# Scaling quotients of half 0 in a PSUM bank, five banks for layer 1, and other orders in three steps of a two-layer transformer kernel

### What does this kernel compute?

```python
x = x + xattn0(layernorm(x), ctx)
x = x + ffn0(layernorm(x))
x = x + xattn1(layernorm(x), ctx, ctx, pos, mask)   # rotary, 8 groups of 4 heads
x = x + ffn1(layernorm(x))

def ffn1(x):                                  # 4 streams of 128 values
    x_norm = x * rsqrt(mean(x * x) + eps)
    Z = (x_norm @ W_res.T + base) / 0.1       # 4 x 4 for each token
    u = v = 0
    for _ in range(50):
        u = -logsumexp(Z + v[None, :], axis=-1)
        v = -logsumexp(Z + u[:, None], axis=-2)
    H_res = (1 - g) * I + g * exp(Z + u[:, None] + v[None, :])
    H_pre, H_post = softmax(...), softmax(...)
    y = einsum(x_streams, H_pre) @ W_branch
    return H_res @ x_streams + y * H_post
```

### What does the change do?

The quotients and logarithms of half 0 (`fac0`, `lse0`) lie in bank 3 of `ring` instead of in SBUF. Layer 1 therefore turns through the five other banks after its first step, and several waits of TensorE name other events. The quiet steps do 8 iterations each and the last step 10, where it was 9 and 5. The step BRIDGE, the last step and the final output products are ordered otherwise, with the final tiles in the order 0, 2, 1, 3. In the mixing, tile 7 is summed on GpSimd in SBUF, where it was summed on TensorE. The diff is cut to its core; the rest of it renames the arguments that pass these banks and orders.

```diff
-DVE_TILES, PE_TILES, POOL_TILE = (4, 5), (0, 1, 2, 3, 6, 7), 7
+DVE_TILES, PE_TILES, POOL_TILE = (4, 5), (0, 1, 2, 3, 6), 7
+FINAL_TILES = (0, 2, 1, 3)
+FIVE_BANKS, FIVE = (4, 5, 0, 1, 2), 2
-BRIDGE, QUIET_STEPS, PER_STEP, LAST_STEP = 9, 5, 9, 5
-HALF0_START, HALF0_ROUND = 5, 6 * PER_STEP + 3
+BRIDGE, QUIET_STEPS, PER_STEP, LAST_STEP = 9, 5, 8, 10
+HALF0_START, HALF0_OPS, HALF0_ROUND = 5, 6 * PER_STEP, 6 * PER_STEP + 1
-        def bank(s, j):
-            return ring[:, (15 * (s % 2) + j) % RING, :]
+        def bank(banks, j):
+            return ring[:, FIVE_BANKS[j % 5] if banks == FIVE else (15 * banks + j) % RING, :]
+        fac0 = ring[:, 3, 0:2 * HT * STREAMS].rearrange("p (a t n) -> p a t n", a=2, t=HT)
+        lse0 = ring[:, 3, 2 * HT * STREAMS:4 * HT * STREAMS].rearrange("p (a t n) -> p a t n", a=2, t=HT)
...
             # TensorE, project_qk: the key product, then query product i
-                        if previous is not None:
+                        if five is not None:
+                            pe.wait_ge(a["vt_out"], five + 1)
+                        elif previous is not None:
                             pe.wait_ge(a["o_split"], previous + GH)
-                    if previous is not None and i >= 1:
+                    if five is not None:
+                        pe.wait_ge(a["o_split"], previous + i + 1)
+                    elif previous is not None and i >= 1:
                         pe.wait_ge(a["o_split"], previous + i)
             # TensorE, step: value transposes, output products, probabilities times values
+                    if five and not last:
+                        pe.wait_ge(a["qk_read"], s * 5 + 6)
-                        pe.wait_ge(a["qk_read"], s * 5 + 5 + i + 1)
+                        pe.wait_ge(a["qk_read"], s * 5 + 5 + i + (2 if five else 1))
-                    pe.wait_ge(a["o_added"], s * 4 - 4 + 2)
+                    pe.wait_ge(a["o_added"], s * 4 - 4 + (3 if five and not last else 2))
+                if last and layer_of(a):
+                    pe.wait_ge(a["o_added"], s * 4 - 4 + 3)
+                    project_out(a, last_bank(3), 3)
...
             # VectorE, scale_half0
                     if n % 3 == 0:
                         over_other = over_cols if side else over_rows
-                        dve.tensor_tensor(t, k, over_other(fac[:, 1 - side, first_half]), ALU.mult).then_inc(half0_order, 1)
+                        dve.tensor_tensor(t, k, over_other(fac0[:, 1 - side]), ALU.mult).then_inc(half0_order, 1)
                     elif n % 3 == 1:
-                        dve.tensor_reduce(red[:, side, first_half], turned(t) if side else t, AX.X, ALU.add).then_inc(half0_order, 1)
+                        src = k if restarted and n == 1 else t
+                        dve.tensor_reduce(red[:, side, first_half], turned(src) if side else src, AX.X, ALU.add).then_inc(half0_order, 1)
                     else:
-                        dve.reciprocal(fac[:, side, first_half], red[:, side, first_half]).then_inc(half0_order, 1)
+                        dve.reciprocal(fac0[:, side], red[:, side, first_half]).then_inc(half0_order, 1)
...
             # VectorE, a quiet step's output additions
-                    for i, (start, count) in enumerate(((27, 1), (28, 8), (36, 8), (44, 6))):
-                        add_out(a, s, h, st.h_prev, (i,))
-                        scale(start, count)
-                o_low(50, 1)
+                    for i in range(HT):
+                        add_out(a, s, r, st.h_prev, (i,))
+                        scale(4 if i else 3)
+                for i in range(QUADS):
+                    o_low(i)
+                    scale(1)
...
             # GpSimd, the mixing of tile 7
+            def add_term(n, j):
+                pool.wait_ge(pool_mixed, n + 1)
+                pool.tensor_tensor(x[:, POOL_TILE, :], x[:, POOL_TILE, :], rot[:, j, :], ALU.add).then_inc(pool_mixed, 1)
```

More of the change, by code:

```diff
@@ L75, in step_of_layer1 @@
     w = 0 if like < 2 else s - 1
-    return Step(s=s, parity=like % 2, h=half_in_layer1(like), h_prev=half_in_layer1(like - 1), h_next=half_in_layer1(like + 1),
+    return Step(s=s, parity=like % 2, banks=FIVE if like else 0, h=half_in_layer1(like), h_prev=half_in_layer1(like - 1), h_next=half_in_layer1(like + 1),
                 n=w + L1_SET, n_next=(0 if like < 1 else s) + L1_SET, o=w + GROUPS, o_prev=(0 if like <= 2 else s - 2) + GROUPS,
@@ L224, in layer_of, with last_bank, final_bank @@
             return 1 if a is att[1] else 0
-        def bank(s, j):
-            return ring[:, (15 * (s % 2) + j) % RING, :]
+        def bank(banks, j):
+            return ring[:, FIVE_BANKS[j % 5] if banks == FIVE else (15 * banks + j) % RING, :]
+        def last_bank(i):
+            return ring[:, (0, 1, 4, 4)[i], :]
+        def final_bank(i):
+            return ring[:, (5, 1, 0, 2)[i], :]
         def turn_bank(m, t):
@@ L285, in o_view, with pv_bank @@
             return o[:].rearrange("p h (f i q) -> p i f h q", f=2, i=QUADS)[:, i]
-        def pv_bank(s, i):
-            return bank(s, 11 + i).rearrange("p (f h q) -> p f h q", f=2, h=GH)
+        def pv_bank(banks, i):
+            return bank(banks, 11 + i).rearrange("p (f h q) -> p f h q", f=2, h=GH)
         table_rows = rot[:].rearrange("p a n -> p (a n)").rearrange("p (t n) -> p t n", n=2 * P)
@@ L471, in _ @@
             reload_wo(2 * GROUPS - 3, GROUPS - 2)
-            for t in (0, 1, 2, 3, 4, 6, 5, 7):
-                if t in DVE_TILES:
+            for t in (0, 1, 2, 3, 4, 6, 7, 5):
+                if t == POOL_TILE:
+                    sp.wait_ge(pool_mixed, STREAMS + 1)
+                elif t in DVE_TILES:
                     sp.wait_ge(mixed, STREAMS * STREAMS * (DVE_TILES.index(t) + 1))
@@ L508, in norm_turn, with project_qk @@
                     last.then_inc(zt_ready, 1)
-            def project_qk(a, h, dst_of, new_set=None, previous=None, prologue=False, products=range(GH + 1), before_last=None):
+            def project_qk(a, h, dst_of, new_set=None, previous=None, prologue=False, products=range(GH + 1), before_last=None,
+                           five=None):
                 if new_set is not None and not prologue:
@@ L555, in step @@
             def step(a, st, first=False, last=False, bridge=False):
-                s, h = st.s, st.parity
+                s, h, r = st.s, st.parity, st.banks
+                five = r == FIVE
                 tables_too = first and not layer_of(a)
@@ L618, in step, with previous_outputs @@
-                if not first:
+                if not first:
+                    def previous_outputs():
+                        pe.wait_ge(a["o_split"], s * 4)
+                        if st.new_o or last:
+                            pe.wait_ge(wo_hi_done, st.o_prev + 1)
+                            pe.wait_ge(wo_lo_done, st.o_prev + 1)
+                if last and layer_of(a):
+                    previous_outputs()
+                    project_out(a, last_bank(0), 0)
+                    project_out(a, last_bank(1), 1)
+                    turn_values()
+                    project_out(a, last_bank(2), 2)
+                elif last:
+                    previous_outputs()
+                    project_out(a, bank(r, 7), 0)
+                    project_out(a, bank(r, 8), 1)
+                    turn_values()
+                    project_out(a, bank(r, 9), 2)
+                    project_out(a, bank(r, 10), 3)
+                elif bridge:
+                    previous_outputs()
+                    bridge_halves(a, st, turn_values)
+                elif first:
+                    project_qk(a, st.h_next, lambda j: bank(r, j), new_set=(st.n_next if st.fresh_next else None),
+                               products=qk_order(first, layer_of(a)))
+                else:
+                    project_qk(a, st.h_next, lambda j: bank(r, j), new_set=(st.n_next if st.fresh_next else None),
+                               previous=s * 4 - 4, five=(s if five else None))
@@ L619, in step @@
                     turn_values()
[L620 to L624, removed]
+                    previous_outputs()
                     for i in range(HT):
-                        pe.wait_ge(a["qk_read"], s * 5 + 5 + i + 1)
-                        project_out(a, lambda j: bank(h, j), (i,))
-                elif last:
-                    project_out(a, lambda j: bank(h, j), (2, 3))
+                        pe.wait_ge(a["qk_read"], s * 5 + 5 + i + (2 if five else 1))
+                        project_out(a, bank(r, 7 + i), i)
@@ L652, in step, with bridge_halves @@
                                     mm.then_inc(a["pv_ready"], 1)
-            def bridge_halves(a, st):
-                s, h = st.s, st.parity
-                def queries(i):
[L659 to L667, removed]
+                if last and layer_of(a):
+                    pe.wait_ge(a["o_added"], s * 4 - 4 + 3)
+                    project_out(a, last_bank(3), 3)
```

(247 more changed lines are left out.)

353 lines of the change are left out of this document (162 added, 191 removed).

### Where does the old version spend its time?

How to read it: one execution, slowest core, us unless ns; L and a number is a source line. 1 busy time by engine, 2 the same in 40 slices (tenths; PEclk the granted TensorE clock), 3 DMA queues, 4 the chain that set the end, 5 groups by cost and what they waited for, 6 DMA issues and landing times.

```text
span 1276.0 us, 20163 instructions
## 1 busy us (share of the span) xinstructions
PE 1158.0 (91%) x7072; PEld 908.8 (71%) x7072; DVE 828.2 (65%) x2096; ACT 546.0 (43%) x924; POOL 590.9 (46%) x374
## 2 busy tenths in 40 slices
PE   6999999999999999999899999999897779876763
PEld 4788888888888887777678888887676667755521
DVE  6654545454544444756665555556399999996997
ACT  4524243333333333325545555553444446432672
POOL 4623131313131312506878888887585577550001
PEclk9999999999999999999999999999898889888886
DMA  8120202020202020102122222222022220100001
GB/s 280 34 84 1 83 0 82 0 82 0 82 0 82 2 73 9 59 1 84 42 84 83 83 84 83 82 83 83 1 83 83 83 83 30 46 0 1 1 17 50
DMA packets 59114, 70.94 MB, mean 56 GB/s; under 512 B 7088, under 2 KB 31280, under 8 KB 59056
## 3 DMA queue, kind: packets, MB, share of 16 engines
q1 hardware_dynamic: 58096, 69.11, 17.1%
q0 software_dynamic: 384, 1.05, 0.4%
q10 hardware_dynamic: 576, 0.02, 0.0%
HBM read 68.07 MB, written 2.10 MB: 55 GB/s over the span
## 4 chain that ended last, share of the span: by engine, by line
PE 65%; DVE 18%; issue 6%; POOL 4%; ACT 4%; DMA 1%; SPq 1%; DVEq 0%; ACTq 0%; POOLq 0%
PE ring L488 19%; PE ring L489 18%; PE ring L490 18%; DVE sink_t L1474 5%; PE scores L572 4%; PE ring L649 3%; DVE fac L1478 2%; POOL rot L1236 2%; DVE red L1476 2%; DVE fac L1879 1%; DVE red L1878 1%; DVE sink_t L1876 1%; POOL q L1239 1%; PE ring L586 1%; DVE o_lo L1610 1%
## 5 line engine op out<-in xcount | busy, mean ns | idle before, releaser
L488 PE MATMUL ring<-z_hi,wq_hi 128*128 128x512 f32 x512 | 201.1, 393 | 3.5 <-DVE z_lo L1428 1.9
L489 PE MATMUL ring<-z_lo,wq_hi 128*128 128x512 f32 x512 | 200.0, 391 | 0.0
L490 PE MATMUL ring<-z_hi,wq_lo 128*128 128x512 f32 x512 | 199.9, 390 | 0.0
L488 PE MATMUL ring<-wo_hi,o_hi 128*128 128x512 f32 x496 | 197.3, 398 | 2.9 <-DVE o_lo L1610 2.0
L490 PE MATMUL ring<-wo_hi,o_lo 128*128 128x512 f32 x496 | 194.1, 391 | 0.0
L489 PE MATMUL ring<-wo_lo,o_hi 128*128 128x512 f32 x496 | 193.8, 391 | 0.0
L1252 POOL TENSOR_TENSOR probs<-probs,row_inv_sb 128x512 f32<-128x512 f32 x64 | 66.0, 1052 | 265.4 <-DVE row_inv_sb L1584 265.4
L1446 DVE TENSOR_TENSOR x<-ring,x 128x512 f32<-128x512 f32 x128 | 87.2, 682 | 136.5 <-PE ring L490 135.0
L1212 POOL TENSOR_TENSOR wq_lo<-wq_raw,wq_hi 128x2048 fp32r<-128x2048 f32 x23 | 106.1, 4611 | 75.4 <-ACT wq_hi L912 75.4
L1212 POOL TENSOR_TENSOR wo_lo<-wo_raw,wo_hi 128x2048 fp32r<-128x2048 f32 x22 | 101.0, 4589 | 63.8 <-ACT wo_hi L912 63.8
L1023 ACT ACTIVATE o_hi<-ring 128x512 fp32r<-128x512 f32 x128 | 65.7, 599 | 140.0 <-PE ring L649 140.0
(11 more groups left out here) (314 smaller groups left out, 2332.7 us busy)
## 6 DMA issues: line engine op xcount, KB each, us to landing
wq_raw<-in_wq SPq DMA_DIRECT2D x23, 1024.0 KB, 5.6
wo_raw<-in_wo SPq DMA_DIRECT2D x22, 1024.0 KB, 5.2
wk_raw<-in_wk SPq DMA_DIRECT2D x15, 256.0 KB, 5.4
wv_raw<-in_wv SPq DMA_DIRECT2D x15, 256.0 KB, 4.9
wk_raw<-in_wkv SPq DMA_DIRECT2D x8, 256.0 KB, 5.6
wv_raw<-in_wkv SPq DMA_DIRECT2D x8, 256.0 KB, 2.7
out_x<-x SPq DMA_DIRECT2D x8, 256.0 KB, 2.2
rot<-in_ctx_t SPq DMA_DIRECT2D x4, 256.0 KB, 7.3
```

Of the source, the lines that this page charges most:

```text
L488: pe.matmul(dst, hi_a[c], hi_b[c], start=(c == 0), stop=False)
L489: pe.matmul(dst, hi_a[c], lo_b[c], start=False, stop=False)
L490: last = pe.matmul(dst, lo_a[c], hi_b[c], start=False, stop=stop and c == n - 1)
```

### What were the times without the change?

| | before |
|---|---|
| time, median of three runs | 1278.53 us |
| profiled execution, its own time | 1277.81 us |
| its span in the profile | 1276.0 us |
| granted TensorE clock, mean | 0.958 |
| TensorE busy | 1158.0 us (91%) |
| VectorE busy | 828.2 us (65%) |
| ScalarE busy | 546.0 us (43%) |
| GpSimd busy | 590.9 us (46%) |

### What did the forecast say?

VectorE was taken to set the pace of the five quiet steps, and TensorE after the change. From 1278.5 us, 46 us for these steps and 3 us for the rest gave 1229.5 us, 8 in 10 between 1219 and 1243.

### Did it help?

The edit saved 4.8% of the run time.

The changed kernel takes 1217.86 us (median of four runs, 1214.33 to 1218.99), against 1278.38 us for the kernel before on the same chip: a ratio of 0.9524, 95% interval 0.9501 to 0.9546, so 60.5 us faster. Forecast were 1229.5 us with a range of 1219 to 1243. The direction was right, and the gain was 11.6 us larger than forecast, just outside the range.

The account below looks back on a forecast made before the run.

Parts of the forecast that it names:

- The five steps after BRIDGE: Five quiet steps: each falls from 40.7 us to TensorE's pace plus small waits, about 31.5 us, gaining 5 x 9.2 = 46 us.
- VectorE's work: In a quiet step: VectorE's busy time falls from 39.19 us to near 28 us, below TensorE's 30.8 us.
- The five banks: In the steps before the quiet ones: they keep their pace with five banks, whose readers are done well before.
- The step that failed: Last step, BRIDGE and mixing together: 3 us gained, with 30 more small operations mostly beside TensorE's final products.
- the term for the side orders: The 3 us of gain estimated for the last step, BRIDGE and the mixing together.
- The strongest counter-case: Multiplies with a PSUM operand still wait for GpSimd; fuller last step and layer 1 bank waits give about 1290 us; slower 0.03.

### Why the prediction named the right cause and missed the time

**The main cause.** Before the change, VectorE set the pace of the five steps in which it scales half 0's matrices: it multiplied two tiles that both lay in SBUF, and a multiply that started inside a GpSimd instruction with two tensor operands, such as a weight split, ended within 0.15 us of that instruction's end. 100 multiplies took 75.9 us, single ones up to 3.86 us where the median was 0.23 us. With the quotients in a PSUM bank, 95 of them take 20.4 us and the longest 0.22 us. With the quotients alone put back into SBUF the kernel took 1254.61 us instead of 1217.86, so with the rest of the change in place this one part brings 36.8 of the 60.5 us. With them in SBUF but GpSimd's wide weight splits cut to a thirty-second, it took 1220.7 us: it is the overlap with GpSimd that costs, not SBUF as such.

The Trainium skill, page "SBUF — State Buffer", section "Who interferes with whom", says that a VectorE instruction with two SBUF inputs contends with a GpSimd instruction that reads SBUF, and that the loser blocks fully rather than slowing down. The traces agree for the splits: with the quotients in SBUF a multiply of 3.46 us ended 0.09 us after the weight split that it had started in. They do not show it for every GpSimd instruction: one multiply that started inside a `tensor_scalar` of GpSimd ended 0.81 us before it (the rows stand in the last section).

**The five steps after BRIDGE, forecast to gain 46 us, gained 40.9.** (BRIDGE is the attention step just before them.) The mechanism was right: VectorE fell below TensorE's time, and the clock in these steps rose from 0.93 to 0.99. From the first value product after BRIDGE to that of the last step the time fell from 201.54 to 160.67 us, 8.2 us a step where 9.2 us was forecast. With the quotients in SBUF and all else changed the five took 195.21 us, so 34.5 us of the gain hang on the place of the quotients and 6.3 us on the rest, the one iteration less in each step among it. The forecast took one step's 9.2 us for all five. Four of them bear it out: from value product to value product they went from 40.8 to 31.8 us on average, 9.0 us each. The first gained only 4.9 us, from 38.45 to 33.52, and the clock makes the difference. Before the change TensorE was busy in it for 31.4 us at a mean clock of 0.96, and in each of the other four for 33.5 us at 0.92. After the change it is busy in it for 33.5 us at 0.93, and in each of the others for 31.5 us at 1.00. With the change TensorE is idle for 4.63 us just ahead of this step, and the step's first products take 0.63 us each where later ones take 0.39.

**VectorE's work was sized well.** Forecast was about 28 us in a step and the windows show 27.07 us.

**The five banks cost nothing, as forecast.** The scores of BRIDGE, ahead of which layer 1 already turns through five banks, start at the same time in both kernels, at 876.62 and 876.77 us.

**The step that failed is the 3 us of gain estimated for the last step, BRIDGE and the mixing together.** With the scaling of half 1 they brought 18.2 us:

- The last step, from its value product to the first scaling of half 1: 47.57 to 38.80 us, 8.8 us. The forecast saw 30 more operations on VectorE there and took them for a load beside TensorE's products. It did not price what leaves the path. Putting the last output product back ahead of probabilities times values, and ten scaling operations back ahead of the outputs' low parts, made this stretch 42.54 us long and the kernel 3.9 us slower (a wait of 1.79 us for a shared bank in it). The rest hangs on the quotients: with them in SBUF the stretch took 43.92 us, 5.1 us more than with them in PSUM, and still 42.23 us with GpSimd's wide splits cut short as well. In both of these TensorE waits 3.9 us for VectorE's low parts of the values, and 1.59 us with the quotients in PSUM.
- BRIDGE with the opening of the step after it: 51.85 to 46.15 us, 5.7 us. The place of the quotients has no part in it: with them in SBUF it took 46.20 us. The rows below show what ends this stretch in both kernels: the value product starts 0.10 us after GpSimd's split of `wv`, so the stretch is as long as the way to that split. The splits start behind the rotation of the keys, and the split of `wq` begins at 915.82 us where it began at 921.35. TensorE makes the key product earlier: two waits ahead of it (1.57 and 1.47 us) are gone, most of its matmuls take 0.39 us where they took 0.63, and the last tile's logits (0.96 us) stand behind it now. The idle time of TensorE itself hardly changed (7.97 and 7.19 us); the value product waits 4.63 us instead of 1.38. Which of the new orders in BRIDGE did it was not tried alone.
- The mixing and the stores: 14.68 to 11.73 us, 2.95 us. TensorE's sums fell from 16 products to 8, and GpSimd sums tile 7 in SBUF (8.07 us busy instead of 4.06). It took 11.70 us with the quotients in SBUF, so their place has no part in it; which of the two did it was not tried alone.
- The scaling of half 1: 83.74 to 82.98 us, as good as unchanged.

Before and after, the split of `wv` and the value product behind it:

```profile
927.11 1.26 POOL L1212 TENSOR_TENSOR wv_lo<-wv_raw,wv_hi 128x512 fp32r<-128x512 f32 x1
928.47 0.47 PE L488 MATMUL ring<-ctx_hi,wv_hi 128*128 128x512 f32 x1 [1.38 <-issue]
```

```profile
921.56 1.26 POOL L1257 TENSOR_TENSOR wv_lo<-wv_raw,wv_hi 128x512 fp32r<-128x512 f32 x1
922.92 0.77 PE L507 MATMUL ring<-ctx_hi,wv_hi 128*128 128x512 f32 x1 [4.63 <-issue]
```

So the term for the five steps was 5 us too large and the term for the side orders 15 us too small, and the time came out 11.6 us below the forecast (the spans of the two profiles differ by 58.9 us, the medians by 60.5). A part of what the side orders brought stood in the trace before: the waits of 1.57 and 1.47 us and the slower matmuls in BRIDGE, and the wait of 4.39 us ahead of the final products.

**The strongest counter-case did not come about.** It had a multiply with its quotients in PSUM wait for GpSimd all the same, for about 1290 us; 95 multiplies between 193 and 223 ns rule that out.

### What carries over to other kernels?

Where VectorE and GpSimd run beside each other, look for small VectorE instructions with a long maximum and a short median, and compare their ends with the ends of GpSimd's instructions; moving the smaller operand into PSUM can take the wait away, if a bank can be spared. Freeing that bank may move a wait to another product that shares a bank, so look for it there: with the quotients put back into SBUF but the five banks kept, TensorE's long wait stood ahead of probabilities times values (5.00 us) and no longer ahead of the value product (7.16 us before). When a change also reorders stages that are off its main path, price each from its own idle time, its clock and what releases its end, not with one round figure.

### What did the runs show of the hardware?

A PSUM operand cost this 128x64 multiply nothing that can be seen (median 220 ns, 226 ns in the kernel before), and a reciprocal of 128x16 that writes PSUM took 257 ns on average where it took 249 ns into SBUF. Not every GpSimd instruction held a multiply of two SBUF tiles to its end. With the quotients in SBUF this multiply started 0.10 us into a `tensor_scalar` of GpSimd and ended at 1131.07 us, where that ended at 1131.88. It still took 0.67 us instead of 0.23, and why is open; in the kernel before one such multiply took 0.66 us.

```profile
1130.30 1.58 POOL L1376 TENSOR_SCALAR wq_raw<-x,mean_var 128x512 f32<-128x512 f32 x1
1130.40 0.67 DVE L1563 TENSOR_TENSOR sink_t<-sink_k,fac 128x64 f32<-128x64 f32 x1
```

An instruction with one SBUF input was also caught: the scaling of the logits of half 0 stands in the timeline of the kernel after beside the split of `wq`.

```profile
915.82 4.56 POOL L1257 TENSOR_TENSOR wq_lo<-wq_raw,wq_hi 128x2048 fp32r<-128x2048 f32 x1
```

```profile
919.05 1.38 DVE L1585 TENSOR_SCALAR sink_z<-logits 128x64 f32<-128x64 f32 x1
```

It ends at 920.43 us and the split at 920.38. The Trainium skill, page "SBUF — State Buffer", section "Who interferes with whom", says that `tensor_scalar` can enter a mode of VectorE that uses both ports and then contends with GpSimd; the row agrees, though no run here took this one wait away.
